# Queries projected with the values, the residual first on VectorE, and score masks written by TensorE

**Profile.** How to read it: one execution, slowest core, us unless ns; L and a number is a source line. 1 busy time by engine, 2 the same in 40 slices (tenths; PEclk the granted TensorE clock), 3 DMA queues, 4 the chain that set the end, 5 groups by cost and what they waited for, 6 DMA issues and landing times.

```text
span 426.5 us, 14479 instructions
## 1 busy us (share of the span) xinstructions
PE 255.0 (60%) x5156; PEld 192.6 (45%) x5156; DVE 328.3 (77%) x897; ACT 247.2 (58%) x951; POOL 194.9 (46%) x324
## 2 busy tenths in 40 slices
PE   1277677876777688687767555160655555401795
PEld 0054445554455455554545443160544454301695
DVE  5456878787878876866877844699788888999586
ACT  3345666757675665566566432277778877777300
POOL 3446467657765774675567241001444444200053
PEclk9995989999999988988999886555788888555989
DMA  6044244434443444244323301850000000000048
GB/s 205 7 109 136 67 117 133 127 74 139 134 141 77 124 127 135 60 129 131 87 84 94 86 31 45 231 164 1 0 2 0 1 0 2 0 0 1 2 133 261
DMA packets 27865, 36.18 MB, mean 85 GB/s; under 512 B 4768, under 2 KB 13216, under 8 KB 27808
## 3 DMA queue, kind: packets, MB, share of 16 engines
q1 hardware_dynamic: 27808, 35.39, 29.3%
HBM read 17.65 MB, written 8.39 MB: 61 GB/s over the span
## 4 chain that ended last, share of the span: by engine, by line
DVE 38%; ACT 21%; PE 19%; issue 17%; POOL 2%; DVEq 1%; DMA 1%; ACTq 0%; SPq 0%; POOLq 0%
DVE m L823 9%; DVE negmax L656 6%; DVE o_ps L817 5%; ACT prob L893 4%; PE o_ps L475 4%; PE s_ps L596 4%; DVE prob L661 3%; PE a_ps L513 3%; DVE z_all L670 3%; PE a_ps L497 3%; ACT s_ps L898 3%; DVE b_ps L817 2%; ACT v_sb L947 2%; DVE o_ps L814 1%; ACT z_all L1046 1%
## 5 line engine op out<-in xcount | busy, mean ns | idle before, releaser
L678 DVE STREAM_TRANSPOSE prob_t<-prob 128x1024 f32<-128x1024 f32 x32 | 39.9, 1246 | 25.3 <-ACT prob L893 25.3
L475 PE MATMUL o_ps<-v_bd,prob_t 128*32 128x68 f32 x2048 | 41.3, 236 | 25.0 <-issue 15.2
L578 PE MATMUL a_ps<-gbd,xr_all 128*128 128x128 f32 x128 | 24.6, 353 | 48.6 <-ACT xr_t L1042 18.2
L475 PEld LDWEIGHTS o_ps<-v_bd,prob_t 128*32 128x32 f32 x2048 | 35.7, 116 | 39.4 <-issue 30.5
L1072 POOL TENSOR_TENSOR z_all<-o_all,rden 128x512 f32<-128x512 f32 x32 | 33.9, 1059 | 40.9 <-ACT rden L912 40.9
L457 PEld LDWEIGHTS s_ps<-k_bd,q_bd 64*64 64x64 f32 x2048 | 38.1, 150 | 31.4 <-issue 25.5
L893 ACT ACTIVATE prob<-prob 128x1024 f32<-128x1024 f32 x32 | 33.9, 1058 | 31.7 <-DVE prob L661 31.7
L457 PE MATMUL s_ps<-k_bd,q_bd 64*64 64x64 f32 x2048 | 42.9, 238 | 13.5 <-issue 11.5
L1092 POOL TENSOR_SCALAR q_bd<-z_all,small_sb,consts_sb 128x512 f32<-128x512 f32 x64 | 48.2, 768 | 5.2 <-ACT z_all L931 5.2
L578 PEld LDWEIGHTS a_ps<-gbd,xr_all 128*128 128x128 f32 x128 | 21.0, 248 | 52.1 <-POOL gbd L1120 46.7
L661 DVE TENSOR_TENSOR prob<-s_ps,negmax 128x1024 f32<-128x1024 f32 x32 | 39.2, 1225 | 5.8 <-DVE negmax L656 5.5
(11 more groups left out here) (137 smaller groups left out, 687.6 us busy)
## 6 DMA issues: line engine op xcount, KB each, us to landing
v_bd<-v_t SPq DMA_DIRECT2D x64, 72.2 KB, 2.1
x_in<-x SPq DMA_DIRECT2D x16, 256.0 KB, 2.8
ctx_in<-ctx SPq DMA_DIRECT2D x16, 256.0 KB, 3.0
x_res<-x SPq DMA_DIRECT2D x16, 256.0 KB, 3.4
xn_scratch<-xn SPq DMA_DIRECT2D x16, 256.0 KB, 2.4
out<-z_all SPq DMA_DIRECT2D x16, 256.0 KB, 2.5
v_bd<-v_t SPq DMA_DIRECT2D x64, 36.1 KB, 2.0
v_bd<-v_t SPq DMA_DIRECT2D x64, 34.0 KB, 2.0
```

The costliest lines, as they stand in the source:

```text
L475: mm = pe.matmul(o_ps[c:c + 32, e // (GT // 2), at:at + QD * HW].rearrange("p (a w) -> p a w", w=HW), prob_t[n.b][:, j, e, h].rearrange("p ...
L578: mm = pe.matmul(a_ps[:, c], row(xr_all, s)[:, c], gbd[s.b][:, t].rearrange("p a i -> p (a i)"), start=True, stop=True)
L678: v.transpose(prob_t[n.b][:].rearrange("p j e h u t -> p (j e h u t)"), prob[n.b][:].rearrange("p a k -> p (a k)")).then_inc(tr, 1)
```

**Starting point.**

| what | us |
|---|---|
| median of 3 runs (lowest, highest) | 429.22 (427.56, 433.73) |
| profiled execution, its time and its span | 428.34, 426.5 |
| busy in the span: VectorE (DVE) | 328.3 |
| busy in the span: TensorE (PE) | 255.0 |
| busy in the span: ScalarE (ACT) | 247.2 |
| busy in the span: GpSimd (POOL) | 194.9 |
| busy from 15 to 243 us (228 us): DVE, PE, ACT, POOL | 172.92, 164.70, 140.82, 140.21 |
| granted TensorE clock from 15 to 243 us | 0.94 of full speed |

**Task.**

```python
# x, ctx: (32, 64, 512); attention over time, 8 heads of 8 channels, window of 16
q, k, v = Wq @ layernorm(x) + bq, Wk @ ctx + bk, Wv @ ctx + bv
dots  = einsum('bhdt,bhdtw->bhtw', q, windows(k)) * scale
attn  = softmax(dots, axis=-1)
x     = x + tanh(g_xattn) * (Wo @ einsum('bhtw,bhdtw->bhdt', attn, windows(v)) + bo)
# second layer, per token (rows of 512 = 4 streams of 128)
xn    = layernorm(x)
H_res, H_pre, H_post = sinkhorn(50 rounds), softmax, softmax of logits(rms_norm(xn))
x     = x + tanh(g_ffn) * (mix(xn, H_res) + branch(xn, H_pre, H_post))
```

**Modification.** Five things are reordered or replaced, in the loop over the pairs. TensorE projects the queries beside the values, in quarters of the array (queries into a_ps, values into b_ps), and the keys alone, over all rows of the array, after the second group's scores. VectorE computes the residual sum (which reads b_ps) before the first group's maximum. ScalarE takes the first group's exponentials before it copies queries, then the values, the deviation, the queries and the keys; the transposed rows are copied ahead of the third pair's deviation. GpSimd spreads the queries after the second normalisation. Every group's mask is written by TensorE in bf16, and ScalarE's mask copies are gone; the next pair's first scores come after the output projection.

```diff
 # SyncE, before the load of the next context
-                        sp.wait_ge(v_mm, s.p + 1)
+                        sp.wait_ge(k_mm, s.p + 1)
 # TensorE: scores(n)
-                    if n.n < NG:
-                        for j in range(BANKS):
-                            pe.matmul(m_ps[n.g * BANKS + j], ident_bf[:],
-                                      mask_bf[:].unsqueeze(1).broadcast_to([P, GT * V, KW]),
-                                      start=True, stop=False, skip_group_check=True)
-                    else:
-                        pe.wait_ge(mk, n.n - (NG - 1))
+                    if n.n >= NG:
+                        pe.wait_ge(sub, n.n - (NG - 1))
+                    for j in range(BANKS):
+                        pe.matmul(m_ps[n.g * BANKS + j], ident_bf[:],
+                                  mask_bf[:].unsqueeze(1).broadcast_to([P, GT * V, KW]),
+                                  start=True, stop=False, skip_group_check=True)
 # TensorE: rows_transposed(m, s1)
-                        pe.wait_ge(v_ev, s1.p + 1)
+                        pe.wait_ge(q_ev, s1.p + 1)
 # TensorE: pair(s)
                     if s1.exists():
                         pe.wait_ge(xn_rdy, s1.p + 1)
+                        pe.wait_ge(c_ld[s1.b], s1.uses * 16)
                         if m3.exists():
                             pe.wait_ge(l_ev, m3.p + 1)
                         elif s.exists():
-                            pe.wait_ge(v_ev, s.p + 1)
-                        pe.matmul(a_ps[:], w5_sb[:, 0, :], xn[s1.b][:], start=True, stop=True).then_inc(q_mm, 1)
-                    if second.exists():
-                        scores(second)
-                    if s1.exists():
-                        pe.wait_ge(c_ld[s1.b], s1.uses * 16)
-                        pe.wait_ge(q_ev, s1.p + 1)
+                            pe.wait_ge(q_ev, s.p + 1)
                         if m2.exists():
                             pe.wait_ge(x2_rdy, m2.p + 1)
                         elif s.exists():
                             pe.wait_ge(k_ev, s.p + 1)
                         lo, hi = halves
-                        pe.matmul(b_ps[lo], w5_sb[lo, 1, lo], ctx_in[s1.b][lo], start=True, stop=True)
-                        pe.matmul(b_ps[hi], w5_sb[hi, 1, hi], ctx_in[s1.b][hi], start=True, stop=True).then_inc(k_mm, 1)
-                        pe.matmul(a_ps[hi], w5_sb[lo, 2, lo], ctx_in[s1.b][lo], start=True, stop=True)
-                        pe.matmul(a_ps[lo], w5_sb[hi, 2, hi], ctx_in[s1.b][hi], start=True, stop=True).then_inc(v_mm, 1)
+                        pe.matmul(b_ps[hi], w5_sb[lo, 2, lo], ctx_in[s1.b][lo], start=True, stop=True)
+                        pe.matmul(b_ps[lo], w5_sb[hi, 2, hi], ctx_in[s1.b][hi], start=True, stop=True).then_inc(v_mm, 1)
+                        pe.matmul(a_ps[lo], w5_sb[lo, 0, lo], xn[s1.b][lo], start=True, stop=True)
+                        pe.matmul(a_ps[hi], w5_sb[hi, 0, hi], xn[s1.b][hi], start=True, stop=True).then_inc(q_mm, 1)
+                    if second.exists():
+                        scores(second)
+                    if s1.exists():
+                        pe.wait_ge(v_ev, s1.p + 1)
+                        pe.matmul(b_ps[:], w5_sb[:, 1, :], ctx_in[s1.b][:], start=True, stop=True).then_inc(k_mm, 1)
                     if second.at(-1).exists():
                         values(second.at(-1))
-                    if second.at(1).exists():
-                        scores(second.at(1))
                     if m2.exists():
                         rows_transposed(m2, s1)
 ...
                         mm.then_inc(wo, 1)
+                    if second.at(1).exists():
+                        scores(second.at(1))
                     if m2.exists():
                         logits(m2)
 # VectorE: pair(s)
-                    if first.exists():
-                        softmax_shift(first)
                     if m2.exists():
                         v.wait_ge(wo, m2.p + 1)
 ...
                         v.scalar_tensor_tensor(x2[m2.b][:], b_ps[:], gains[:, 0:1], x_res[m2.b][:],
                                                ALU.mult, ALU.add).then_inc(x2_rdy, 1)
+                    if first.exists():
+                        softmax_shift(first)
+                    if m2.exists():
                         v.wait_ge(x2_rdy, m2.p + 1)
 # ScalarE: pair(s)
                     if first.at(-1).exists():
                         outputs(first.at(-1))
+                    if first.exists():
+                        exponentials(first)
+                    if s1.exists():
+                        a.wait_ge(v_mm, s1.p + 1)
 ...
+                        a.activation(v_sb[s1.b][:, PAD:PAD + T], b_ps[:], ACT.Identity,
+                                     bias=small_sb[:, C_BV:C_BV + 1]).then_inc(v_ev, 1)
+                    if m2.exists():
 ...
+                        inverse_deviation(m2, st2, mv2, ln2, ln2_a, y2)
                     if s1.exists():
                         a.wait_ge(q_mm, s1.p + 1)
 ...
                         a.copy(q_sb[s1.b], a_ps[:]).then_inc(q_ev, 1)
-                    if first.exists():
-                        exponentials(first)
-                    if m2.exists():
 ...
-                        inverse_deviation(m2, st2, mv2, ln2, ln2_a, y2)
-                    if first.exists():
-                        masks(first)
                     if s1.exists():
 ...
-                        a.activation(v_sb[s1.b][:, PAD:PAD + T], a_ps[:], ACT.Identity,
-                                     bias=small_sb[:, C_BV:C_BV + 1]).then_inc(v_ev, 1)
 ...
                         exponentials(second)
-                        masks(second)
+                    if m2.exists():
+                        a.wait_ge(xt_mm, m2.p + 1)
 ...
+                        a.copy(xr_t[m2.b][:], a_ps[:]).then_inc(xt_ev, 1)
 ...
                         inverse_deviation(s3, st1, mv1, ln1, ln1_a, y1)
-                    if m2.exists():
-                        a.wait_ge(xt_mm, m2.p + 1)
 ...
-                        a.copy(xr_t[m2.b][:], a_ps[:]).then_inc(xt_ev, 1)
 # GpSimd: pair(s): the block of m2 (mean, refine_and_apply to xn2) now stands ahead of the block of s1 (q_bd)
```

More of the change, by code:

```diff
@@ L227, in build @@
             sem(s) for s in ("q_mm", "k_mm", "v_mm", "q_ev", "q_rdy", "k_ev", "v_ev", "vt"))
-        mk, sc, mx, sub, ex, tr, pv, ld, ov, rd, nrm, oc = (
-            sem(s) for s in ("mk", "sc", "mx", "sub", "ex", "tr", "pv", "ld", "ov", "rd", "nrm", "oc"))
+        sc, mx, sub, ex, tr, pv, ld, ov, rd, nrm, oc = (
+            sem(s) for s in ("sc", "mx", "sub", "ex", "tr", "pv", "ld", "ov", "rd", "nrm", "oc"))
         wo, xres, x2_rdy = sem("wo"), sem("xres"), sem("x2_rdy")
@@ L893, in exponentials @@
                     a.activation(prob[n.b][:], prob[n.b][:], ACT.Exp, scale=SCALE).then_inc(ex, 1)
[L895 to L899, removed]
                 def outputs(m):
@@ L925, in pair @@
                         outputs(first.at(-1))
+                    if first.exists():
+                        exponentials(first)
+                    if s1.exists():
+                        a.wait_ge(v_mm, s1.p + 1)
+                        if s1.at(-2).exists():
+                            a.wait_ge(vt, s1.p - 1)
+                        settle(a)
+                        a.activation(v_sb[s1.b][:, PAD:PAD + T], b_ps[:], ACT.Identity,
+                                     bias=small_sb[:, C_BV:C_BV + 1]).then_inc(v_ev, 1)
+                    if m2.exists():
+                        a.wait_ge(st2, m2.p + 1)
+                        if m2.at(-2).exists():
+                            a.wait_ge(xn2_rdy, m2.p - 1)
+                        settle(a)
+                        inverse_deviation(m2, st2, mv2, ln2, ln2_a, y2)
                     if s1.exists():
@@ L965, in pair @@
                         exponentials(second)
-                        masks(second)
+                    if m2.exists():
+                        a.wait_ge(xt_mm, m2.p + 1)
+                        if m2.at(-2).exists():
+                            a.wait_ge(l_mm, m2.p - 1)
+                        settle(a)
+                        a.copy(xr_t[m2.b][:], a_ps[:]).then_inc(xt_ev, 1)
                     if s.fixed and s.p == PAIRS + 1:
@@ L975, in pair @@
                         inverse_deviation(s3, st1, mv1, ln1, ln1_a, y1)
-                    if m2.exists():
-                        a.wait_ge(xt_mm, m2.p + 1)
-                        if m2.at(-2).exists():
-                            a.wait_ge(l_mm, m2.p - 1)
-                        settle(a)
-                        a.copy(xr_t[m2.b][:], a_ps[:]).then_inc(xt_ev, 1)
                     if m2.exists():
@@ L1082, in pair @@
                         divide(first.at(-1))
+                    if m2.exists():
+                        pool.wait_ge(st2, m2.p + 1)
+                        settle(pool)
+                        pool.tensor_copy(row(mv_all, m2), mv2[m2.b][:]).then_inc(mvc, 1)
```

(5 more changed lines are left out.)

**Predicted.** VectorE was taken to set the pace: of its 39.6 us of waits on ScalarE at most about 27 could go (402 us). TensorE as second limit holds back some 11, leaving about 16: 413 us, range 402 to 426.

**After the run.** Run time went down by 5.3%.

The changed kernel takes 405.91 us (median of 10 runs, 404.9 to 407.8); the kernel before takes 429.95 us beside it (10 runs, 424.61 to 433.73). The ratio is 0.9474, 95% interval 0.9438 to 0.951: 24 us less. The profiled execution has a span of 404.2 us.

What follows compares the result with a forecast made beforehand.

Steps and rivals of the forecast that it cites:

- VectorE sets the pace, and the waits on ScalarE are what can go: Pair loop: VectorE busy 172.9 of 228 us, idle mostly in waits for exponentials (23.8 us) and values (15.8 us).
- the floor that it drew for VectorE's waits alone: Transposes' waits for exponentials: 29 at 0.4 us, 12 us, stay; at most about 27 of 39.6 us go, near 402 us.
- TensorE as a second limit that holds back 11 us: TensorE's pair round, about 10.8 us busy plus 1 to 1.9 us of masks and waits, comes to 13.5 to 14 us.
- The exponentials held up by the copy of the queries: ScalarE's queue: the queries' copy (0.58 us, itself 1.11 us late) precedes the exponentials; first group's probability transpose waits 1.54 us.
- The residual first: VectorE's residual, put first in the pair, gives b_ps back about 2.4 us earlier.
- The way to the other side: Next pair's scores and masks precede logits and values, so outputs ahead of ScalarE's exponentials come late: 15.4 us round, about 435 us.

**Why the prediction was right, and where a step of it missed.**

**The main cause.** The kernel became faster, 429.95 to 405.91 us, because ScalarE's two mask copies, 1.0 us each in every pair, no longer stand ahead of instructions that VectorE waits for. With every mask written by TensorE and nothing else changed, the kernel before took 414.34 us: 16 us below 429.95 us, or 12 us below the mean of its two quickest runs in the same rounds (424.53 and 429.0 us). With the whole change and the copies put back behind the exponentials it took 419.9 us; with the same copies moved to where ScalarE idles, 407.0 us. Those two kernels do the same work: 12.9 us come from the place alone. VectorE's step (from one transpose of the values to the next, one per pair) fell from 14.39 to 12.79 us, and its two waits on ScalarE from 39.6 to 17.8 us. A smaller part goes with TensorE's granted clock: in four of 13 steps of the kernel before it was 0.89, and these were 0.8 to 1.5 us longer than the usual 14.07 us, some 5 us of the gain together (an estimate, worked out at the end).

**VectorE sets the pace, and the waits on ScalarE are what can go: right.** It was busy 172.92 us in the loop before and 171.59 us after. ScalarE was busy 141 of 228 us before, far from full; what counted was the order in its queue. The Trainium skill, page "PSUM — Partial Sum Buffer", section "Engine vs sequencer instructions", calls ScalarE's queue strictly first in, first out; the trace agrees: in one pair of the kernel before the first exponentials began at 168.56 us, though the shift that they need had ended at 164.61 + 1.22 = 165.83 us.

**The size: direction and range right, the gain too small.** The prediction was 413 us, 16 us of gain; the floor that it drew for VectorE's waits alone, 402 us, was nearer than its own forecast. That floor counted 0.4 us for each of 29 waits for exponentials, 12 us, as bound to stay. In the loop this was right: 27 waits took 0.36 to 0.43 us. Four at the loop's two ends took 1.3 to 1.4 us each and one for the values 1.4 us, so 17.8 us stayed.

**The step that failed: TensorE as a second limit that holds back 11 us.** It charged TensorE 1 to 1.9 us a pair for the masks and expected its own round to become 13.5 to 14 us. The step was 12.79 us. VectorE waited for TensorE's scores once, 6.4 us for the first ones of all. A pair of mask matmuls took about 0.61 us, so 1.2 us a pair of batches, well inside that estimate, but they fell into time that TensorE had: it still stood idle 0.4 to 0.8 us at three places in a pair, for the normalised rows, the queries and the values' copy (TensorE's waits in the changed kernel from 120 to 162 us, about three pairs: us in total, times, longest):

```profile
PE a_ps L488 <- POOL xn L342: 3.0, 4, 0.8
PE s_ps L449 <- POOL q_bd L1093: 1.9, 4, 0.5
PE b_ps L526 <- ACT v_sb L927: 1.8, 3, 0.7
```

The kernel with the masks in ScalarE's idle places took 407.0 us, so TensorE's mask matmuls held back nothing that can be measured. The sum also fits only a step of 15.0 us, the one pair that the prediction read, which is one of the four longer ones. From the mean step of 14.39 us a round of 13.5 to 14 us would have left 6 to 14 us of gain, not the 16 us that it named, and TensorE's work was 10.3 us a pair (164.70 us over 16 pairs), not 10.8 us.

**The exponentials held up by the copy of the queries: mostly misread.** The prediction saw that copy in front of them and took it for the obstacle. Put back in front of them, with the rest of the change kept, it gave 410.39 us, 4.5 us more, and the interval (ratio 0.9378 to 0.967) doesn't part it from the change. The queries were late before because the second group's mask copy stood at the head of a longer chain: mask, transposed rows, logits, values product, queries, exponentials. In the pair that the prediction read, the clock came on top: the projection of the queries took 1.99 us at 0.53, against 1.12 us at 1.00, and the transposes waited 1.54 us. In the six pairs before it they had waited 0.5 to 0.7 us.

**The residual first: right, though the prediction put no price on it.** It said that b_ps comes free earlier. With the residual behind the shift again the kernel took 415.74 us, 9.8 us more: TensorE then waits about 1.5 us a pair for b_ps (19.6 us in 13 waits). These prices don't add up to the gain (14 us for the copies put back, 9.8 for the residual, 4.5 for the queries make more than 24 us), so they overlap.

**The way to the other side** (late outputs, since the scores stand ahead of the logits) didn't come: in the changed kernel the outputs ended before the shift did (at 127.64 and 128.09 us in one pair). What stays open is how the 7 to 8 us beyond the masks divide among the reorderings.

**What to carry to other kernels.**

An instruction on a half idle engine costs by what stands behind it in that engine's order: follow the late instruction's chain back until it meets something that the chain doesn't need, and move that. Before it is moved, look at both sides, who stands behind it and who waits for it: the same 1 us copies gave 407.0 us in one place, 419.9 us in another, and 437.89 us in the old order, where TensorE stopped 2 us a pair for one of them and its clock fell. When one engine's waits shrink, ask for a second limit by the slack in that engine's order, not by its busy share.

**What the runs showed of the hardware that wasn't expected.**

TensorE's granted clock fell behind some waits, and the same work then took about 1.7 times as long. The fence has busy times and granted clock (the third number from the right) of three stretches of the kernel before with only the places of its two mask copies changed (437.89 us): scores after a wait of 2.05 us, the output projection behind them, and scores 9 us later.

```profile
133.63:135.50 1.87, 1.87 (x64) 1.79 (x64) 1.30 (x4) 1.19 (x2) 1.87 (x3) 0.50 0.38 86
136.60:139.80 3.20, 3.20 (x17) 1.70 (x16) 2.96 (x4) 1.50 (x2) 1.20 (x3) 0.57 0.36 80
142.99:144.10 1.11, 1.11 (x69) 1.11 (x72) 0.00 (x0) 0.96 (x3) 0.72 (x1) 1.00 0.79 234
```

64 score matmuls took 1.98 us at 0.50, the 1.2 GHz level, and 1.16 us at 1.00, the 2.4 GHz level; the output projection took 3.31 us at 0.57, and 1.95 us in the changed kernel at 1.00. The Trainium skill, page "TensorE: Matmul & The Clock Gate", section "What's actually happening", says that the throttled state is the default and activity releases it; the trace agrees as far as the drop follows a wait, but not each wait has one: in an earlier step of the same kernel, behind the same 2.05 us, the scores took 1.16 us at 1.00. As far as one step can show it, the drops are what made that kernel slower: its one full step at 1.00 took 13.21 us, the later ones, at 0.78 to 0.88, 14.73 to 15.93 us.

In the kernel before, four of the 13 steps were 0.8 to 1.5 us longer than the usual 14.07 us, all at 0.89, and in the first of them the projection of the queries took 1.99 us at 0.53. Two steps, a usual one and that one:

```profile
127.18:141.25 14.07, 10.05 (x309) 6.97 (x302) 11.41 (x15) 9.24 (x21) 9.29 (x19) 1.00 0.40 110
141.25:156.23 14.98, 11.62 (x308) 7.80 (x301) 11.40 (x14) 9.23 (x21) 9.73 (x19) 0.89 0.44 126
```

Some 5 us of the profiled gain are such steps (an estimate, 14.39 less 14.07 us over 16 pairs), which the changed kernel, at 1.00, doesn't have. What a lower clock costs differs with where it falls: another step of the kernel before, at 0.88, took 14.01 us, no longer than usual. With the copies in ScalarE's idle places the clock was 0.94 in the loop, steps at 0.87 or 0.88 took 12.90 to 13.40 us against 12.68 to 13.00 us at 1.00, and the kernel took 407.0 us.
